# Mixture of experts on one core: the place of GpSimd's parameter copy and of the third expert's weight load

**Trace summary.** How to read it: one execution, slowest core, us unless ns; L and a number is a source line. 1 busy time by engine, 2 the same in 40 slices (tenths; PEclk the granted TensorE clock), 3 DMA queues, 4 the chain that set the end, 5 groups by cost and what they waited for, 6 DMA issues and landing times.

```text
span 476.1 us, 13085 instructions
## 1 busy us (share of the span) xinstructions
PE 430.4 (90%) x4280; PEld 388.0 (81%) x4280; DVE 305.5 (64%) x532; ACT 290.2 (61%) x608; POOL 298.4 (63%) x457
## 2 busy tenths in 40 slices
PE   7607599999959999999999999999999999999990
PEld 6407499998948999999989999898899999989880
DVE  5898355776736757757757757545566667785650
ACT  6605528978647778778678674554555556554450
POOL 5630272676778778777777877756656666575351
PEclk9955789999989999999999999999999999999997
DMA  8989549446443554331343441332233332111221
GB/s 307 337 226 356 219 146 339 83 135 150 156 73 69 125 157 89 78 63 37 49 63 124 60 69 26 65 58 46 40 50 50 52 49 43 34 25 28 25 33 20
DMA packets 27178, 49.46 MB, mean 104 GB/s; under 512 B 8267, under 2 KB 21645, under 8 KB 24941
## 3 DMA queue, kind: packets, MB, share of 16 engines
q0 software_dynamic: 13632, 18.00, 23.3%
q1 hardware_dynamic: 9280, 30.45, 18.2%
q10 hardware_dynamic: 4205, 0.17, 0.5%
HBM read 40.08 MB, written 17.83 MB: 122 GB/s over the span
## 4 chain that ended last, share of the span: by engine, by line
PE 65%; DVE 8%; POOL 7%; issue 6%; ACT 4%; DMA 4%; POOLq 1%; DVEq 1%; ACTq 0%
PE bank L1240 45%; PE y_banks L1308 13%; DMA out<-area,cto 3%; POOL out L623 3%; PE bank L1201 3%; ACT area L775 2%; PE bank L1225 1%; DVE stage L1069 1%; DVE area L1044 1%; DVE area L1042 1%; PE y_banks L1116 1%; POOL area L588 1%; ACT area L799 1%; ACT area L789 1%; DVE w_hi L1011 1%
## 5 line engine op out<-in xcount | busy, mean ns | idle before, releaser
L1240 PE MATMUL bank<-area,w_hi 128*128 128x256 f16 x1536 | 255.5, 274 | 4.9 <-DVE area L1044 4.9
L1240 PE MATMUL bank<-area,w_lo 128*128 128x256 f16 x768 | 210.1, 274 | 0.0
L789 ACT ACTIVATE area<-bank,cprm 128x256 f32<-128x256 f32 (+1 forms) x264 | 132.8, 556 | 70.1 <-PE bank L1240 63.2
L1240 PEld LDWEIGHTS bank<-area,w_hi 128*128 (+1 forms) x1536 | 150.8, 99 | 22.9 <-issue 5.2
L623 POOL DMA_INDIRECT out<-area,cto x71 | 120.9, 1703 | 44.0 <-issue 24.8
L1042 DVE CAST area<-area 128x512 f16<-128x512 f32 (+1 forms) x144 | 63.7, 443 | 128.0 <-ACT area L789 117.0
L1044 DVE TENSOR_TENSOR area<-area 128x512 f16<-128x512 f32 (+1 forms) x144 | 99.2, 689 | 5.0
L588 POOL DMA_INDIRECT area<-x_ext,cfrom x65 | 69.5, 1069 | 37.9 <-POOL cfrom L583 27.8
L1308 PE MATMUL y_banks<-w_hi,area 128*128 (+1 forms) x520 | 90.7, 273 | 0.9 <-DVE area L1044 0.9
L1240 PEld LDWEIGHTS bank<-area,w_lo 128*128 (+1 forms) x768 | 75.5, 98 | 9.0
L799 ACT ACTIVATE area<-area,cw 128x256 f32<-128x256 f32 x71 | 32.2, 499 | 68.2 <-DVE area L1049 49.6
(11 more groups left out here) (200 smaller groups left out, 463.4 us busy)
## 6 DMA issues: line engine op xcount, KB each, us to landing
stage<-in_weights SPq DMA_DIRECT2D x10, 1024.0 KB, 6.7
area<-in_x SPq DMA_DIRECT2D x8, 512.0 KB, 7.1
x_ext<-in_x SPq DMA_DIRECT2D x8, 512.0 KB
out<-in_x SPq DMA_DIRECT2D x8, 512.0 KB, 7.6
w_lo<-in_weights SPq DMA_DIRECT2D x4, 1024.0 KB, 8.7
w_hi<-in_weights SPq DMA_DIRECT2D x2, 1024.0 KB, 9.6
out<-area,cto POOLq DMA_INDIRECT x71, 3.9
area<-x_ext,cfrom POOLq DMA_INDIRECT x65, 3.0
```

The source lines that it names most:

```text
L789: ins = act.activation(to[:, m * T + u * wide:m * T + (u + 1) * wide], ps_h[layer][b][:, a * T + u * wide:a * T + (u + 1) * wide], ACT.Rel ...
L1240: ins = nc.tensor.matmul(banks[m // 2][:, (m % 2) * T:(m % 2) * T + wide], weight, xp[:, cols], start=(k == 0 and n == 0), stop=(k == chun ...
```

**Old kernel.**

| what | value |
|---|---|
| median of 3 runs | 474.41 us |
| the profiled execution's own time | 477.79 us |
| its span on the core | 476.1 us |
| TensorE matmul busy | 430.4 us, 90% |
| VectorE / ScalarE / GpSimd busy | 305.5 / 290.2 / 298.4 us |
| mean granted TensorE clock | 0.954 of full |
| DMA, slice from 35.7 to 47.6 us | 9 tenths busy, 356 GB/s |
| DMA, slice from 47.6 to 59.5 us | 4 tenths busy, 219 GB/s |

**Task.**

```python
gate = xn @ wg_W + wg_b + (genre_embed @ gg_W + gg_b)      # xn: x, RMS-normalized
gate_w = jax.nn.softmax(gate, axis=-1)
topk_w, topk_i = jax.lax.top_k(gate_w, TOP_K)
cw = jnp.sum(jax.nn.one_hot(topk_i, E, dtype=x.dtype) * topk_w[..., None], axis=-2)
h1 = jax.nn.relu(jnp.einsum('bsh,ehm->bsem', x, W1) + b1)
h2 = jax.nn.relu(jnp.einsum('bsem,emn->bsen', h1, W2) + b2)
out_e = jnp.einsum('bsen,enh->bseh', h2, W3) + b3
return x + jnp.einsum('bseh,bse->bsh', out_e, cw)
```

**Change tried.** SyncE now waits for the second gather before it loads chunk 4, the first one of the third expert (`FRONT` is 2), and not only before chunk 6; the copy of the residual rows stays ahead of chunk 6, and so behind chunks 4 and 5. In GpSimd's turn the copy of the parameters of tile `i + 2`, with the wait that belongs to the paired tiles, goes from behind the gather to the beginning.

```diff
             for e in range(E):
                 label = sp.value_load(order[0:1, e:e + 1], min_val=0, max_val=E - 1)
                 for q in (2 * e, 2 * e + 1):
+                    if q == 2 * FRONT:
+                        sp.wait_ge(s_xg[1], SUB * 16)
                     if q == PLACES:
-                        sp.wait_ge(s_xg[1], SUB * 16)
                         copy_out(OUT_EARLY, OUT_PARTS)
                     if BEFORE[q] is not None:
                         wait_lows(sp, BEFORE[q])
@@
             def step(i, s, first=False, late=None, next2=True, next4=True):
                 s1, s2 = (s + 1) % RING, (s + 2) % RING
+                if i + 2 == PAIRED_AT:
+                    pool.wait_ge(s_wsq, 4 * E)
+                if next2:
+                    experts = copy_parameters(i + 2, s2)
                 copy_columns(cto[:, s, :], tab_to, i, s_idx)
                 if next4:
                     gather_next(i + 1, s1)
@@
                     pool.wait_ge(s_idx, 2 * looked + (i - looked) + 2)
-                if i + 2 == PAIRED_AT:
-                    pool.wait_ge(s_wsq, 4 * E)
-                if next2:
-                    experts = copy_parameters(i + 2, s2)
                 if late is not None:
                     link(parameters(late))
```

**Effect.** New time over old: 0.9953, so close to no change.

| | before | after |
|---|---|---|
| median | 474.69 us (20 runs, 472.26 to 476.27) | 472.62 us (20 runs, 470.20 to 475.11) |
| ratio, 95% interval | 1 | 0.9953 (0.9933 to 0.9973) |
| the profiled execution's own time | 477.79 us | 471.30 us |
| its span | 476.1 us | 469.6 us |

The change makes the kernel faster by 0.47%, 2.1 us. I had forecast 7.4 us less, 467.0, and the measured median lies outside my range. The two profiled executions differ by 6.5 us, three times the difference of the medians, and that is the first thing to notice: the trace of the kernel before, on which the prediction rests, comes from an execution that took 3.1 us more than the median of its 20 timed runs and more than the slowest of them.

A forecast was written before the change was run, and what follows sets the result against it. The prediction took TensorE to bound the kernel from tile 0 on. From 474.4 us it took 5 for the start and 3.9 for the parameter copy, added 1.5 for delayed residual rows: 467.0 us, between 463.5 and 471.5.

The forecast's parts named there:

- The start: First gather, TensorE waiting 5.83 us: with two weight loads held back, stores into x_ext land some 5 us earlier; gain 5 us.
- The price of the queue: Residual rows queue behind the two loads, may delay the first scatter-add; GpSimd's late chain gives back 1.5 us.
- The parameter copy: Near 136 us: moved ahead of the column copies, it ends 3.9 us earlier; TensorE's wait 4.9 to about 1; gain 3.9.
- the step that no engine waits for the copy in the other turns: GpSimd's other turns: the parameter copy only changes places, since no engine waits for it.
- The rival that was priced: No gain at start, first scatter-add held 5.9 us, TensorE's wait grows by 2: 476.4 us; slower given 0.06.

**Why the prediction was wrong in its size, and right in its direction.**

The main cause of the small result: holding the third expert's weight loads back is worth only about 2 us at the start (468.91 against 470.69 us, where the scatter-add is not held) and costs 3.7 us later, because the last five eighths of the residual rows queue behind these loads and the first scatter-add waits for them. The parameter copy alone brings more than the whole change. Measured one by one:

| what was changed | time | against the kernel before |
|---|---|---|
| parameter copy alone | 470.69 us | 0.9916 (0.9899 to 0.9934) |
| weight loads alone | 474.78 us | 0.9997 (0.9966 to 1.0028) |
| both (the change) | 472.62 us | 0.9953 (0.9933 to 0.9973) |
| both, and the scatter-add not held by the late rows | 468.91 us | 0.9874 (0.9846 to 0.9901) |

The weight loads alone make no difference. By the differences between the kernels, the parameter copy took off 3.9 us, the loads without the hold another 1.8, and the hold put 3.7 back: 2.0 us less in all, against the 2.1 measured. I had summed 3.9 and 5 less and 1.5 back.

**The start, forecast at 5 us: the step that failed.** The prediction held that stores into x_ext (the DRAM rows that the first gather reads), slowed by the weight loads, kept the first gather back from 46.6 to 55.1 us. That was read from one execution of 477.79 us, slower than any of the 60 other executions of that kernel (up to 477.02, median near 474.5). In another one, of 474.45 us, the first gather began at 48.17, 0.9 us after the tables were written, and TensorE waited 2.46 us in place of 5.83; the 3.4 us between these waits are all that the two executions differ by. In that execution the same six loads were under way, so the loads alone do not make the gather wait for the stores; why the stores came so late in the first one stays open. In the usual execution there were never 5 us to win at the stores. What two loads less do bring is that the gathered rows fly shorter: from the second gather instruction to the first transpose it took 5.9 us with all six loads and 3.7 us (50.86 to 54.55) with four, and TensorE's wait fell from 2.46 to 0.70. From 48 to 52 us the DMA engines moved 421 GB/s with six loads and 47 with four. The clock, which the prediction left out here too, added to it: from 56 to 60 us it was granted at 0.61 behind the longer wait and at 1.00 behind the shorter, for 32 matmuls and 41. Tile 0 was finished 2.1 to 2.6 us earlier. The Trainium skill, "DMA: Bandwidth & Descriptors", section "Issuing engines are not separate DMA queues", says that transfers started from different engines run on the same 16 DMA engines and interleave; the traces agree, since loads from SyncE's queue lengthen gathers from GpSimd's.

**The price of the queue, forecast at 1.5 us: sized too small.** The mechanism was the one named: two loads ahead of the residual rows delay them, and the first scatter-add with them. Its size was off, 3.7 us by the medians with and without the hold (472.64 and 468.91 us, side by side). In the change ScalarE has tile 0's rows weighted at 76.4 us, but GpSimd stands until 81.5 and issues the add at 82.3; with the late rows written to a scratch tensor, same traffic, it issued at 78.8. The prediction named GpSimd's late chain but gave no working for its 1.5 us. It left out that GpSimd has little slack from there to tile 6 (from 84 to 130 us it waited only 0.9 us for another engine; the rest was its own instructions and the gaps between them), so that the delay returns twice: ScalarE waits 7.6 us for parameters instead of 3.7, TensorE 3.0 instead of 1.4. And it left out the clock. After TensorE's longest wait there, 2.0 us, the granted clock was 0.64 for 4 us, so most of that stretch ran at the lower of the two levels, 1.2 GHz, and 25 matmuls passed instead of 39. With 1.2 us waited instead, it stayed at 1.00. The longer waits are 1.6 us of the 3.7, and 14 matmuls at 0.10 us each some 1.4 more, an estimate from these stretches. The Trainium skill, "TensorE: Matmul & The Clock Gate", section "Part 1: The HAM clock gate", says that only half and full rate occur; the 0.64 fits as a mixture of both.

**The parameter copy, forecast at 3.9 us: the size held, in part by luck.** The prediction read off that the copy would come some 4 us earlier, and shorten TensorE's wait by as much. Moved alone it took 3.9 us off (474.55 to 470.69), and TensorE's wait ahead of tile 6 fell from 4.6 to 1.1. By the traces that is a balance. From tile 0 to tile 6 5.2 us are gained, the shorter wait and a clock that no longer falls (0.65 for 4 us behind the wait of 4.6). Then 2.4 us are given back by tile 21; of these 1.3 are a wait of TensorE near 299 us behind a new parameter wait of 3.6 us on ScalarE, since TensorE has run ahead of GpSimd's computation of the last parameters. So the clock, which I did not price, and the later loss offset each other in part, and the step that no engine waits for the copy in the other turns failed. (The two traced executions differ by 2.8 us only, as the one with the copy alone, 471.66 us, is the slowest of its six.)

**The rival that was priced.** The way to slower, 476.4 us, assumed no gain at the start and a larger wait of TensorE at tile 6. With the loads alone, the start did gain 2.6 us in the trace and all of it was lost by the finishing of tile 3, behind a wait of TensorE of 4.7 us ahead of tile 4; the wait at tile 6 did not grow but went. With both parts of the change the wait there was 2.0 us, against 4.6 before.

Could the queue be ordered otherwise? With the residual rows put ahead of the two loads the kernel took 475.84 us. ScalarE then stood 4.1 us for the third expert's weights before it weighed tile 0, and TensorE 2.6. In the traces the 2.1 MB of loads and 2.6 MB of rows both have a user between 73 and 77 us, while the queue begins on them only at 62. Releasing the loads after the first gather instead of the second, or spreading the rows, was not tried.

**What to carry to other kernels.**

Before a wait in a trace is priced, hold the profiled execution's own time against the timed runs: 477.79 beside 474.33 to 475.23 was visible before the forecast, and the excess sat in the very wait that I took as the largest gain. A transfer held back frees its stretch and loads a later one: look up what stands behind it in the same queue, and which engine waits there. And where one engine's turns follow each other with little slack, a delay at the first turn can come back at later ones that another engine waits for, with the clock's fall on top.

**What the runs showed of the hardware.**

A wait of TensorE of 2.0 us was followed by 4 us at a granted clock of 0.64 (25 matmuls where 39 pass at 1.00), one of 2.46 us at the start by 4 us at 0.61, one of 1.2 us by no fall; in the kernel with the loads alone, after a wait of 4.7 us, the clock stood at 0.72 from 112 to 116 us. With four weight loads ahead of it instead of six, so that the DMA engines moved 47 GB/s from 48 to 52 us and not 421, the flight of 256 gathered rows was 3.7 us and not 5.9. The spread of the times differs by kernel: 470.2 to 475.1 us in the change, 472.3 to 477.0 in the kernel before (60 runs), 472.5 to 477.7 with the residual rows ahead of the loads, but 468.1 to 469.4 (5 runs) with the late rows written aside and 470.0 to 471.7 (6 runs) with the copy alone. The hold of the first scatter-add does not explain it alone, since the kernel before has none in its traces and spreads as far; the cause is open.
